# First attention: scores in the order of key tiles, weighted values one quarter behind them, maxima one and five eighths groups ahead

## What was changed

The scores of every group now go by key tile (all four heads of one tile, then the next tile), which before only the last group did. Weighted values of a tile follow one quarter behind its scores, in the same step. Maxima run one and five eighths groups ahead: only four units of group 1 are placed before the first scores. The transpose of the next group's maxima moves from score 3 to score 9 of a step, its transfer from behind score 4 to behind score 10. Group 1 takes its rows by the transfer, too. The stores of the results and the waits in the next layer follow.

```diff
-    SCORES, TURN = G * NT, 4
+    SCORES, TURN, AHEAD = G * NT, 10, 5
-    def head_and_part(s, k):
-        return (k % G, k // G) if s.k == GROUPS - 1 else (k // NT, k % NT)
+    def head_and_part(k):
+        return k % G, k // G
...
         def store_heads(s):
-            if s.exists(-2):
-                g, p = s.group(-2), s.half(-2)
+            if s.exists(-1):
+                g, p = s.group(-1), s.half(-1)
...
+        def maximum(g, u):
...
+        def second_group(s):
+            maximum(1, 0)
+            pe.wait_ge(ident_ready, 2)
+            pe.wait_ge(first_copied, 2 * H)
+            keep_busy(pe, pv_ps[:, :].rearrange("p (r d) -> p r d", r=4), identb, 3)
+            maximum(1, 1)
+            yield
+            pe.wait_ge(max_parts_done, 2)
+            for h in range(G):
+                first_rows(h, first_ps[h])
+            yield
+            maximum(1, 2)
+            yield
+            for u in range(3, AHEAD - 1):
+                maximum(1, u)
+            yield
...
-                if s.exists(1) and s.k > 0 and k == TURN - 1:
-                    ...
-                if s.exists(2) and k % 2 == 1:
-                    ...
-                if s.exists(-1) and k % NT == NT - 1 and s.k < GROUPS - 1:
-                    weighted(s, -1, k // NT)
-                if s.k == GROUPS - 1 and k in (7, 11):
-                    weighted(s, -1, k // 4 * 2 - 2)
-                    weighted(s, -1, k // 4 * 2 - 1)
-                if s.k == GROUPS - 1 and k == 15:
-                    weighted(s, 0, 0)
-                    weighted(s, 0, 1)
-                if s.k == GROUPS and k in (3, 7):
-                    weighted(s, -1, 2 + k // 4)
+                if s.k == 0 and k == 0:
+                    maximum(1, AHEAD - 1)
+                if s.exists(1) and k == TURN - 1:
+                    turn_maxima(s)
+                m = 2 * G * (s.k + 1) + AHEAD + k // 2
+                if k % 2 == 1 and m < 2 * G * GROUPS:
+                    maximum(m // (2 * G), m % (2 * G))
+                if k == NT - 1 and s.exists(-1):
+                    weighted(s, -1, NT - 1)
+                if k % NT == NT - 1 and k >= NT and s.exists(0):
+                    weighted(s, 0, k // NT - 1)
...
-                if s.exists(-2) and k == 1 and s.k < GROUPS - 1:
-                    copy_out(s, -2)
+                if s.exists(-1) and k == NT + 1 and s.k < GROUPS:
+                    copy_out(s, -1)
...
-                if s.exists(1) and s.k > 0 and k == TURN:
+                if s.exists(1) and s.k >= 0 and k == TURN:
                     g, p, i = s.group(1), s.half(1), s.slot(1)
-                    act.wait_ge(max_rows_done, g - 1)
+                    act.wait_ge(max_rows_done, g)
                     act.dma_start(Q[i][KROW:KALL, p * G:(p + 1) * G, :], max_rows[:, p, :]).then_inc(max_rows_in_Q[p], 16)
```

More of the change, by code:

```diff
@@ L349, in attention0 @@
     programs = Programs()
-    SCORES, TURN = G * NT, 4
-    def head_and_part(s, k):
-        return (k % G, k // G) if s.k == GROUPS - 1 else (k // NT, k % NT)
+    SCORES, TURN, AHEAD = G * NT, 10, 5
+    def head_and_part(k):
+        return k % G, k // G
     ffn.worn = ([(s, B) for s in (stats_done, moments_done, v_done, w_clipped, w_rounded, w_sums_done, w_chain, ffn.recip_done)]
-                + [(s, 16) for s in (first_copied, first_filled, had_loaded, ident_loaded)] + [(max_turned, GROUPS - 2)]
+                + [(s, 16) for s in (first_copied, first_filled, had_loaded, ident_loaded)] + [(max_turned, GROUPS - 1)]
                 + [(first_casts, 4), (ident_ready, 4), (first_chain, 3), (turn_ready, 3), (pool_chain, 9 * B), (preset, 3 + NB),
@@ L362, in attention0 @@
                 + [(s[i], 16 * ((B - 1 - i) // NB + 1)) for s in (x_loaded, c_loaded, cT_loaded) for i in range(NB)]
-                + [(s, 32) for s in w_loaded] + [(s, 112) for s in max_rows_in_Q]
+                + [(s, 32) for s in w_loaded] + [(max_rows_in_Q[p], 16 * (B - 1 + p)) for p in range(2)]
                 + [(s, 32) for s in ffn.sums_loaded + ffn.recips_stored] + [(s, 96) for s in ffn.rows_loaded])
-    SPREAD = (4, 7, 10, 13)
     def transfers(i, laps):
@@ L375, in ring @@
         if s.k == GROUPS - 1:
-            return wide[(SCORES + 1 - 5 + (use if use < TURN else use - 1)) % 5]
+            return wide[(SCORES - TURN + (use if use < TURN else use - 1)) % 5]
         if s.k == GROUPS - 2 and use > TURN:
-            return wide[(use - 5) % 5]
+            return wide[(use - TURN - 1) % 5]
         return ring_ps[(s.k * (SCORES + 1) + use) % 3]
-    wide = [max_ps[1][:, 0], max_ps[1][:, 1]] + [ring_ps[((GROUPS - 2) * (SCORES + 1) + use) % 3] for use in range(2, 5)]
+    wide = [max_ps[1][:, 0], max_ps[1][:, 1]] + [ring_ps[((GROUPS - 2) * (SCORES + 1) + use) % 3] for use in range(TURN - 2, TURN + 1)]
     def use_of(k):
@@ L404, in wait_ring @@
             if s.exists(1 - back):
-                at_least(pe, max_rows_done, s.group(1 - back) - 1)
+                at_least(pe, max_rows_done, s.group(1 - back))
         elif s.exists(-back):
@@ L629, in step @@
                                 weight_sum(i, c)
+                    if s.k in TOTALS and u == 4:
+                        weight_total(TOTALS.index(s.k))
                     if s.k in TOTALS and u == 5:
-                        weight_total(TOTALS.index(s.k))
+                        weight_scale(TOTALS.index(s.k))
                     if s.k in TOTALS and u == 6:
-                        weight_scale(TOTALS.index(s.k))
+                        weight_inverse(TOTALS.index(s.k))
                 dve.wait_ge(max_taken, g * (2 * G) + 2 * G)
-                at_least(dve, max_turned, g - 3)
+                at_least(dve, max_turned, g - 2)
                 if g == 2:
                     dve.wait_ge(first_rows_filled, G)
-                if g == 3:
-                    dve.wait_ge(first_rows_filled, 2 * G)
                 dve.tensor_copy(max_parts[:, p, 0:G * NT], neg_max[:, p, :]).then_inc(max_parts_done, 1)
-                if s.k in TOTALS:
-                    weight_inverse(TOTALS.index(s.k))
                 dve.wait_ge(max_parts_done, 2 * g + 1)
@@ L713, in turn_queries, with first_rows @@
             pe.matmul(ps[64:96, :], high, q_split[:, 0, 2, :], start=False, stop=True).then_inc(first_filled, 1)
-        def first_rows(p, h, ps):
+        def first_rows(h, ps):
             for t in range(NT):
                 c = h * NT + t
-                last = pe.matmul(ps[KROW:KALL, t * 128:(t + 1) * 128], max_parts[:, p, c:c + SCORES + 1:SCORES], identb[:, :], start=True, stop=True)
+                last = pe.matmul(ps[KROW:KALL, t * 128:(t + 1) * 128], max_parts[:, 0, c:c + SCORES + 1:SCORES], identb[:, :], start=True, stop=True)
             last.then_inc(first_rows_filled, 1)
@@ L730, in weighted @@
                 at_least(pe, out_copied, g)
[L731 to L734, removed]
+            pe.wait_ge(exp_done, g * SCORES + (t + 1) * G)
             for j in range(G):
@@ L738, in weighted @@
             last.then_inc(pv_done, 1)
+        def maximum(g, u):
+            b, half = g // 2, g % 2
+            i, lap = b % NB, b // NB
+            if u == 0 and half == 0 and b > 0:
+                pe.wait_ge(Q_loaded[i], transfers(i, lap + 1))
+                pe.wait_ge(K_loaded[i], transfers(i, lap + 1))
+            if b == 0 and u % 2 == 0:
+                pe.wait_ge(first_copied, 2 * (half * G + u // 2) + 2)
+            at_least(pe, max_taken, g * (2 * G) + (u - 1))
+            h = half * G + u // 2
+            for j in range(2):
+                m = (u % 2 * 2 + j) * 128
+                last = pe.matmul(max_ps[u % 2][:, j, :], Q[i][0:KROW, h, m:m + 128], K[i][0:KROW, h, :],
+                                 start=True, stop=True)
+            last.then_inc(max_filled, 1)
@@ new lines, in turn_maxima @@
+        def turn_maxima(s):
+            g, p = s.group(1), s.half(1)
+            pe.wait_ge(max_parts_done, 2 * g + 2)
+            if s.k == 1:
+                pe.wait_ge(ident_ready, 4)
+            wait_ring(pe, s, TURN)
+            if s.k in TOTALS:
+                i = TOTALS.index(s.k)
+                pe.wait_ge(w_sums_done, 4 * i + 4)
+                pe.matmul(ring(s, TURN)[:, 128:132], w_ones[:, :], w_sums[:, i, :], start=True, stop=True).then_inc(w_total_filled, 1)
+            pe.transpose(turned(s), max_parts[:, p, :], identb[:, :]).then_inc(max_turned, 1)
@@ new lines, in first_group @@
+        def first_group(s):
+            pe.wait_ge(turn_ready, 2)
+            pe.wait_ge(k_split_done, 1)
+            turn_keys(0)
+            pe.wait_ge(q_split_done, 1)
+            turn_queries(0)
+            turn_keys(1)
+            turn_queries(1)
+            for u in range(2 * G):
+                maximum(0, u)
+                if u % 2 == 1 and u < 2 * G - 1:
+                    for h in (u + 1, u + 2):
+                        turn_keys(h)
+                        turn_queries(h)
```

(42 more changed lines are left out.)

## The program it belongs to

```python
def _L0_xattn_ref(q, k, v):          # q, k, v: (64, 128, 512)
    N_HEAD = 8                       # 16 channels in each head
    qh = q.reshape(b * h, d // h, m)
    kh = k.reshape(b * h, d // h, -1)
    vh = v.reshape(b * h, c // h, -1)
    scale = 1.0 / jnp.sqrt(jnp.asarray(d // h, dtype=q.dtype))
    qk = jnp.einsum('bdm,bdn->bmn', qh, kh) * scale
    sm = jax.nn.softmax(qk, axis=-1)
    ret = jnp.einsum('bmn,bcn->bcm', sm, vh)
    return ret.reshape(b, c, m)
x = x + _L0_xattn_ref(_layernorm(x, axis=-1), ctx_2048, ctx_2048)
x = x + _L0_ffn_ref(_layernorm(x, axis=-1), L0_ffn_w_up, L0_ffn_w_down)
x = x + _L1_xattn_ref(_layernorm(x, axis=-1), ctx_2048, ctx_2048)
x = x + _L1_ffn_ref(_layernorm(x, axis=-1), ...)
```

## The kernel as it stood

| what | value |
|---|---|
| time, median of 3 runs | 536.28 us (536.2 to 536.51) |
| span of the profiled execution | 533.4 us (slowest of 8 cores; 528.1 to 533.4) |
| TensorE, matmuls | 482.3 us busy, 90% |
| VectorE | 392.6 us, 74% |
| ScalarE | 330.8 us, 62% |
| GpSimd | 251.6 us, 47% |
| maxima reduced on VectorE, 128 of them | 151.0 us, 1217 ns each |
| exponentials on ScalarE, 256 | 135.7 us, 611 ns each |
| small transfer (16 KB, reciprocals), issue to landing | 1.7 us |
| parts of Q and of K (128 KB each), issue to landing | 5.6 and 6.5 us |

### Profiler output for the unedited kernel

How to read it: one execution, slowest core, us unless ns; L and a number is a source line. 1 busy time by engine, 2 the same in 40 slices (tenths; PEclk the granted TensorE clock), 3 DMA queues, 4 the chain that set the end, 5 groups by cost and what they waited for, 6 DMA issues and landing times. The chain is left out here.

```text
span 533.4 us, 9753 instructions; the slowest of 8 cores (528.1 to 533.4 us)
## 1 busy us (share of the span) xinstructions
PE 482.3 (90%) x3382; PEld 234.2 (44%) x3382; DVE 392.6 (74%) x667; ACT 330.8 (62%) x819; POOL 251.6 (47%) x306
## 2 busy tenths in 40 slices
PE   2898999999999999988898799999989989898994
PEld 0232222222222222347787555555554836556461
DVE  5789989888998888217787767788775557667584
ACT  4537676788677887976877547888861225243222
POOL 2977617099910575676862323735514012121352
PEclk9988999999999999998999899999999999999998
DMA  8599192829767442534002003666600000000022
GB/s 183 74 224 213 39 192 62 158 73 257 131 75 103 62 139 89 162 102 126 1 5 57 2 2 77 166 164 166 160 1 1 1 1 2 1 1 1 1 80 79
DMA packets 40697, 45.79 MB, mean 86 GB/s; under 512 B 7194, under 2 KB 27082, under 8 KB 40650
## 3 DMA queue, kind: packets, MB, share of 16 engines
q1 hardware_dynamic: 39598, 44.02, 37.4%
q10 hardware_dynamic: 1052, 1.16, 0.7%
HBM read 27.57 MB, written 6.42 MB: 64 GB/s over the span
## 5 line engine op out<-in xcount | busy, mean ns | idle before, releaser
L620 DVE TENSOR_REDUCE a_neg_max<-banks 128x2 f32<-128x1024 f32 x128 | 151.0, 1217 | 24.6 <-PE banks L797 23.8
L849 ACT ACTIVATE a_P<-banks 128x512 f32<-128x512 f32 x256 | 135.7, 611 | 47.1 <-PE banks L762 45.8
L762 PE MATMUL banks<-a_Q,a_K 98*128 98x512 bf16 x256 | 79.9, 385 | 1.6 <-ACT a_P L849 0.6
L797 PE MATMUL banks<-a_K,a_Q 96*128 96x512 bf16 x256 | 77.7, 389 | 2.2 <-DVE a_neg_max L620 2.1
L736 PE MATMUL banks<-a_P,a_V 128*32 128x512 f32 x512 | 68.2, 611 | 0.0
L762 PEld LDWEIGHTS banks<-a_Q,a_K 98*128 98x128 bf16 x256 | 20.9, 96 | 82.8 <-ACT a_P L849 50.8
L1802 ACT ACTIVATE c_P<-banks,c_bias 128x128 f32<-128x128 f32 x128 | 45.5, 372 | 2.5 <-DVE c_bias L1639 2.5
L580 POOL TENSOR_SCALAR x_res<-x_res 128x1024 f32<-128x1024 f32 x8 | 29.0, 3626 | 13.2 <-ACT x_res L879 12.8
L797 PEld LDWEIGHTS banks<-a_K,a_Q 96*128 96x128 bf16 x256 | 22.9, 99 | 28.1 <-issue 4.6
L1634 DVE TENSOR_REDUCE banks<-banks 128x4 f32<-128x512 f32 x32 | 22.2, 694 | 10.2 <-PE banks L1712 10.0
L1802 ACT ACTIVATION_READ_ACCUMULATOR c_P<-banks,c_bias 128x1 f32 x128 | 27.2, 212 | 0.0
(11 more groups left out here) (296 smaller groups left out, 1081.6 us busy)
## 6 DMA issues: line engine op xcount, KB each, us to landing
a_Q<-a_q_split SPq DMA_DIRECT2D x42, 128.0 KB, 5.6
a_K<-a_k_split SPq DMA_DIRECT2D x42, 128.0 KB, 6.5
w_first_in<-in_x_dram SPq DMA_DIRECT2D x14, 256.0 KB, 5.0
heads_out<-a_out_sb SPq DMA_DIRECT2D x13, 256.0 KB, 2.2
w_third_in<-in_ctxT_dram SPq DMA_DIRECT2D x8, 256.0 KB, 7.2
x_res<-in_w_upT_dram SPq DMA_DIRECT2D x4, 512.0 KB, 11.3
x_res<-in_w_downT_dram SPq DMA_DIRECT2D x4, 512.0 KB, 7.3
c_KD<-in_ctxT_dram SPq DMA_DIRECT2D x32, 64.0 KB, 2.1
```

The lines of the kernel that those rows point to most:

```text
L620: dve.tensor_reduce(neg_max[:, p, 2 * u:2 * u + 2], max_ps[u % 2][:, :, :], AX.X, ALU.max, negate=True).then_inc(max_taken, 1)
L762: pe.matmul(ring(s, use_of(k))[:, :], K[i][:, h, n:n + 128], Q[i][:, h, :], start=True, stop=True).then_inc(scores_filled, 1)
L797: last = pe.matmul(max_ps[u % 2][:, j, :], Q[i][0:KROW, h, m:m + 128], K[i][0:KROW, h, :], start=True, stop=True)
L849: act.activation(P[p][j][:, part, :], ring(s, use_of(k))[:, :], ACT.Exp, scale=SCALE).then_inc(exp_done, 1)
```

## On the chip

Run time went up by 3.6%.

The changed kernel takes 556.79 us (median of 4 runs) against 536.24 us before, a ratio of 1.0358 (interval 1.033 to 1.0387): 20.6 us slower between the medians, where 534.8 us was forecast. In one of the four runs the cores of one die ran at a lower clock (585.17 us); the ratio goes by the other three (552.53 to 557.5 us) and comes to 19.2 us. The spans are 553.9 us after and 533.4 us before.

The account below looks back on a forecast made before the run. TensorE was taken to set the pace once the first attention runs, VectorE close behind; 1 us at the hand-over plus 1.5 us behind it, less about 1 us of stalls, gave net 1.5 us: 534.8 us, between 531.0 and 538.8.

Parts of the forecast that it names:

- the price of the transfer: Maxima's rows, issued six scores later in each step: 3 to 4 us left before use, about 1 us of stalls in all.
- The strongest other side: Maxima's rows' transfer late in half of the steps, 0.8 us each, 5.6 us in all, 539.4 us; slower had 0.31.
- The gain of 2.5 us: 1 us at the hand-over to the next layer plus 1.5 us from fewer weighted values behind it on TensorE.
- The earlier start: Step 0 starts near 30 instead of 37.05, 7 us earlier, as scores no longer wait for all of group 1's maxima.
- 1 us of gain at the hand-over: Step 14 into next layer: of 5 us earlier start about 1 us left, as late maxima hold the next layer's statistics.

## Review

### Why the prediction was wrong

**The main cause.** The changed kernel took 556.79 us against 536.24 us because the transfer that brings the maxima's rows into Q arrives later than the scores that need them. With the wait for these rows taken out of the changed kernel (rows of ones in their stead, so that no maximum is subtracted in groups 1 to 15, and the transfers sent to HBM) it took 536.78 us, 20.0 us less, and the ratio to the kernel before fell from 1.0358 to 1.0012. With the transpose and its transfer alone moved from scores 3 and 4 to scores 9 and 10, in the kernel before, that kernel took 553.36 us, 17.6 us more. So the changed kernel loses nothing clear of noise without the wait, and the late transfer is nearly enough for the loss by itself.

**The step that failed: the price of the transfer.** The prediction saw that 3 to 4 us would be left between the end of the transfer's issue and its use, instead of 7 to 8 (its own figures, 8.5 us into a step of 11.4 us, leave 2.9; in the changed kernel one issue ended at 199.50 us, and TensorE was free for the scores at 203.54). It then charged 1 us for all steps together. It took the 1.7 us in which a 16 KB transfer of reciprocals lands, and put little on top, although the same page of the profile has 5.6 and 6.5 us for the 128 KB transfers that are in flight beside it. In the changed kernel, where TensorE did wait, the first scores came 4.7 to 8.1 us after the issue began. Sent to HBM, in the run without the wait, the same 8 KB landed in 4.6 us (median). On the slowest core the rows cost 13.1 us of waiting in 9 steps, on the others 9.4 to 12.9 us. The Trainium skill, "DMA: Bandwidth & Descriptors", section "Anatomy of one DMA — SWDGE (gpsimd) path", gives about 2.0 us of fixed cost for a transfer issued from GpSimd. Taken over as an estimate for this one, which ScalarE issues, that figure would leave no wait; here the measurement decides. The Trainium skill, "DMA: Bandwidth & Descriptors", section "Rules for kernel authors", says that transfers issued from different engines run on the same 16 transfer engines and interleave. One case fits this: in the kernel before with only the transfer late, ScalarE issued the 8 KB among twelve transfers of 128 KB issued by SyncE, and with the transfer engines busy at a share of 1.17 they took 6.9 us. The pattern does not hold throughout: in the changed kernel the longest case, 8.1 us, came at a share of 0.59, and one of 4.65 us at 1.13. No run here took the large transfers away, so why the rows land so late is not shown.

**A term that was missing: the clock behind a wait.** The prediction counted a wait as its length. In the kernel before with only the transfer late, a wait of 2.37 us on TensorE was followed by 4.7 us at a granted clock of 0.50, that is 1.2 GHz, in which a quarter of a step took 5.4 us instead of 2.84. In the changed kernel a wait of 3.43 us was followed by 4.4 us at 0.61, and the quarter took 4.5 us. So these two quarters took 2.5 and 1.6 us longer, on top of the waits of 2.37 and 3.43 us. Behind waits of up to 1.61 us in the changed kernel the granted clock stayed at 1.00. The Trainium skill, "TensorE: Matmul & The Clock Gate", section "HAM oscillation — how this bites in real kernels", describes this: TensorE idles for a transfer, its clock goes down, and the work behind starts cold. The trace agrees, with 0.50 and 0.61 behind the two waits. Over many steps the clock is the smaller part. From the transfer's issue in step 1 to that in step 13 the changed kernel took 160.8 us and the run without the wait 150.0 us; 7.9 us of these 10.9 us were waits for the rows, which leaves 3.0 us for the clock and all else. In the kernel before with only the transfer late the same stretch took 18.0 us more (166.5 against 148.5), with 11.1 us of waits, which leaves 6.9 us.

**The strongest other side was named, and sized too small.** It had the transfer late in half of the steps by 0.8 us each, 5.6 us in all and 539.4 us, which lay outside the prediction's own range (to 538.8 us). The slowest core waited in 9 steps by 1.5 us on average (13.1 / 9), and the clock came on top.

**The gain of 2.5 us did not show either.** The earlier start is real: first scores at 30.23 instead of 37.05 us. But with the wait for the rows taken out, the kernel was at 536.78 us, a ratio of 1.0012 (0.9998 to 1.0027), so all else in the change brought nothing. Two sizes were off. First, step 14, the last but one, was to begin 5 us earlier; in that run it began at 207.50 us against 210.24 before, so of the 7 us at the start a good 2.7 were left. Second, the prediction left 1 us of gain at the hand-over to the next layer, whose first transpose came at 219.82 us before; in that run it came at 221.60 us, 1.8 us later. The statistics of the next layer, which stand behind the late maxima on VectorE, began 6.7 us into step 14 instead of 2.3. ScalarE stood for 3.07 us waiting for what comes of them and TensorE for 2.00 us behind it, and then the granted clock fell to 0.76 (215 to 220 us) and 0.56 (220 to 225 us), where the kernel before has 1.00: four scores took 1.95 and 1.91 us, against 1.03 to 1.36 us there. The last weighted values ended at 236.33 us (235.27 + 1.06) against 235.41 before. That the late maxima would hold the hand-over was in the prediction; that it would take the whole gain was not. Placing ScalarE's first normalisation behind the whole of step 14's exponentials moved the time to 538.25 us, 1.5 us worse, so the order of that one piece is not the remedy. That the late maxima are what took the gain is read from the trace; the one run that had the maxima early at the hand-over and next to no wait for the rows took 548.72 us for other reasons and does not settle it.

**What stays open.** With the maxima two groups ahead and the transpose at score 3, but the weighted values still one quarter behind, TensorE waited for the rows only once (0.4 us), and the kernel still took 548.72 us. TensorE waited about 0.4 us for the first weighted values of most steps, steps 1 to 14 took 7.3 us longer than before, and the first scores ran at a low clock (0.78 granted from 20 to 40 us). The shorter distance of the weighted values does not explain this by itself, as the changed kernel without the wait has it too and is at 1.0012. The lead of two groups may have a share in it: with the transpose at score 9 it made the changed kernel about 8 us slower (ratio 1.0513 against 1.0358). Why is not shown.

### What to carry to other kernels

A transfer inside a loop has to be given the time in which it lands beside the others that are in flight, not the time of a small one alone. Read how long it has between issue and use, and compare that with the landings of the large transfers in the same stage (here 5.6 and 6.5 us for 128 KB), whatever its bytes; the small one here took 4.7 to 8.1 us in the changed kernel. Where TensorE is the engine that sets the pace, look at the granted clock behind each wait: where it fell, the work behind waits of 2.37 and 3.43 us took 2.5 and 1.6 us longer here, and behind waits of up to 1.61 us it stayed at 1.00. Moving work earlier in one stage brought nothing here, where the last piece of another engine's work, the maxima on VectorE, did not move with it but came later.

### What the runs showed of the hardware that was not expected

- An 8 KB transfer, issued by ScalarE, took 4.7 to 8.1 us in the changed kernel from the start of its issue to the first matmul that waited for it. With the transpose back at score 3 one took 9.2 us, and with the maxima two groups ahead and the transpose late the first one took 11.7 us (45.81 to 57.51). Sent to HBM, 15 of them landed in 4.6 us (median).
- With the rows' transfer late and the maxima two groups ahead, one wait reached 7.3 us on the slowest core.
- A wait of 2.37 us was enough for the granted clock of the next 4.7 us to be 0.50. Waits of 0.16 to 1.61 us in the changed kernel left it at 1.00.
